# Attention: one running GpSimd sum for four key steps of a half-group, three denominator passes for four, and one block with its value products first

## The chip, the cores and the metric

The kernel runs on one core of one Trainium2 chip. The metric is the device time of one execution in microseconds (us); lower is better. Five engines work side by side: TensorE (PE in the profile; PEld is its weight load), VectorE (DVE), ScalarE (ACT), GpSimd (POOL) and SyncE (SP), whose queue issues the DMAs. They wait for each other on semaphores.

## What is computed

One Flamingo-like layer over 4 batches of 1024 tokens, width 512: cross-attention with 16 heads of 32, then a feed-forward part with a piecewise linear GELU on a grid of 1/256. Cut to the part that the change touches:

```python
scores = jnp.einsum('bhsd,bhtd->bhst', qh, kh) / np.sqrt(D_K)
attn = jax.nn.softmax(scores, axis=-1)
out = jnp.einsum('bhst,bhtd->bhsd', attn, vh)
...
x = x + jnp.tanh(g_xattn[0]) * _L0_xattn_ref(_layernorm(x, axis=-1), ctx_1024, ...)
x = x + jnp.tanh(g_ffn[0]) * _L0_ffn_ref(_layernorm(x, axis=-1), ...)
```

The softmax's denominator is a sum over all 1024 keys of the exponentials. The kernel sums them apart from the value products and divides at the end.

## The kernel before

Three stages follow one another: projections and attention in one block of code (`project_pass`, `attend_pass`), then the output projection (`merge_pass`), then the feed-forward part (`feed_pass`). Only `attend_pass` is changed.

**Half-groups and steps.** Attention runs over 4 batches x 8 half-groups (`HALVES`): a half-group is 4 heads (`GH`) and 512 queries. Each has 8 steps (`KT`), one for each 128 keys: 256 steps in all, in 128 pairs `q`. A step's exponentials, 128 keys x 4 heads x 512 queries in float32, go into one of 4 buffers of `probs` (`PS`).

**PE works in blocks of two steps.** `step(b, s)` of the tensor program does something for even `s` only. In the list `ORDER` it writes 8 score tiles (S, `scores`, L780), for steps s-1 and s, and among them 8 maximum tiles (T, `scores_for_max`, L202), which belong to a half-group that comes later. Then comes one denominator pass (`weigh_ones`, L813) for the pair of steps s-4 and s-3, then the value products (`weigh_v`, L794) of steps s-2 and s-1. I call the block of even step s "block s", counted within a half-group as 2, 4, 6 and 8. Block 8 scores the half-group's last step and the next one's first, and the half-group's third and fourth denominator pass lie in blocks 8 and 10, so block 10 is block 2 of the next.

**The other engines.** ScalarE's `exps` (L708) turns each score tile into exponentials. In front of a step's first tile it waits until the buffer is free: value products done (`pv_done`), and pair added (`sum_done`). After the first step of a half-group it copies the numerator of the one before (`read_numerator`, L714). GpSimd's `add_pair` (L672) adds the two steps of a pair into `psum[q % 2]` once both are there and the denominator pass that last read that buffer is done (`ones_done`). One pass is 4 float32 matmuls by a column of ones, one for each head, 8 records in the profile; four passes accumulate in `den_ps`. VectorE reduces each T tile (`maxima`, L209), and once per half-group it turns the maxima into rows (`turn_maxima`, L213 to L228, in block 4), copies and inverts the denominator (`spread` and `invert`, L733 and L738, behind block 2) and spreads the inverse (`gather`, L742, behind block 4). GpSimd multiplies numerator and inverse (`normalise`, L678) and SyncE stores (L632). SyncE also writes the maxima's rows (L189), which the first score of a half-group waits for (`rows_in`).

**What sets the order.** Every engine's program is written out by hand, without a scheduler; engines run in their own order and meet only in semaphore waits:

```python
def add_pair(b, q):
    pool.wait_ge(ones_done, PAIRS * b + q + 1)
    pool.wait_ge(exp_done, GH * (BSTEPS * b + 2 * q + 2))
...
for q in range(BEFORE):
    add_pair(0, q)
    if q == 2:
        lead.all_stored(pool)
    if q in (2, 3, 4):
        pool.wait_ge(sum_done, q + 3)
        nc.gpsimd.memset(ks[q - 1][STACK:MROWS].bitcast(F32), 1.0).then_inc(rows_set, 1)
```

The three memsets fill two rows of the key buffers of groups 1, 2 and 3, once, at the start of attention; GpSimd does them between its adds. The very last pair is not added (`added`): PE takes both steps of it straight from `probs` (L803).

Of the kernel before, what the change touches and what calls it, by code (L numbers as in the profile page):

```python
# [25 lines left out]
ALU = mybir.AluOpType  # L26
# [66 lines left out]
PS = 4  # L93
ONES_LAG = 4
SPREAD_AT = KT + 2
FIRST_ORDER = "TSTSTSST"
# [483 lines left out]
def attend_pass(nc, lead, block, inputs_read, store_rest, oT):  # L580
    with ExitStack() as ctx:
# [84 lines left out]
        def _(pool):  # L666
            def add_pair(b, q):

                pool.wait_ge(ones_done, PAIRS * b + q + 1)
                pool.wait_ge(exp_done, GH * (BSTEPS * b + 2 * q + 2))  # L670
                slot = 2 * q % PS
                nc.gpsimd.tensor_tensor(psum[q % 2][:], probs[:, slot], probs[:, slot + 1], ALU.add).then_inc(sum_done, 1)  # L672
# [7 lines left out]
            BEFORE = 10  # L680
# [6 lines left out]

            for q in range(BEFORE):
                add_pair(0, q)
                if q == 2:  # L690
                    lead.all_stored(pool)
                if q in (2, 3, 4):
                    pool.wait_ge(sum_done, q + 3)
                    nc.gpsimd.memset(ks[q - 1][STACK:MROWS].bitcast(F32), 1.0).then_inc(rows_set, 1)
                    pool.wait_ge(rows_set, q + 1)
# [4 lines left out]
        def _(act):  # L700
            def exps(b, s):
                for j in range(GH):
                    act.wait_ge(st_done, GH * (BSTEPS * b + s) + j + 1)
                    if j == 0:

                        act.wait_ge(pv_done, BSTEPS * b + s + 1)
                        act.wait_ge(sum_done, PAIRS * b + s // 2 + 1)
# [21 lines left out]
        def _(dve):  # L729
            def spread(b, h):  # L730
                dve.wait_ge(ones_done, PAIRS * b + KT // 2 * (h + 1) + 2)
# [13 lines left out]
            BEFORE = KT + ONES_LAG  # L745
            def step(b, s):
# [8 lines left out]
                if s >= BEFORE and s % KT == BEFORE % KT:  # L755
                    gather(b, (s - BEFORE) // KT)
# [8 lines left out]
        def _(pe):  # L765
# [32 lines left out]
            def weigh_ones(b, q):  # L798
                first, last = q % (KT // 2) == 0, q % (KT // 2) == KT // 2 - 1
# [7 lines left out]
                pe.wait_ge(sum_done, PAIRS * b + q + 3)  # L807
                if isinstance(b, int) and b == 0 and q == 0:
                    pe.wait_ge(pj_free, over)
                if first:  # L810
                    pe.wait_ge(den_read, HALVES * b + q // (KT // 2) + 1)
                for j in range(GH):
                    mm = nc.tensor.matmul(den_ps[j * DH:(j + 1) * DH], ones[:], psum[q % 2][:, j],  # L813
# [12 lines left out]
            def step(b, s):  # L826
# [5 lines left out]
                if s >= ONES_LAG:  # L832
                    weigh_ones(b, (s - ONES_LAG) // 2)
                for v in (s - 2, s - 1):
                    if v >= 0 and exists(b, v, BSTEPS):
                        weigh_v(b, v)

# [791 lines left out]
```

## Time and profile before

| | |
|---|---|
| median of 3 runs | 1966.2 us (1965.26 to 1968.05) |
| the profiled execution | 1967.12 us, of which the span of the profile is 1965.3 us |
| PE busy | 1882.3 us, 96% of the span |
| VectorE busy | 1466.9 us, 75% |
| ScalarE busy | 1065.4 us, 54% |
| GpSimd busy | 974.4 us, 50% |
| mean TensorE clock granted | 0.985 of full |
| first score tile, last denominator record of attention | at 306.7 us, at 1190.8 us |

The profile tells of one execution. A timeline row gives start and duration of an instruction, or of neighbours that it merges (the count behind x), then engine, line, operation, tiles written <- read, and in brackets how long the engine stood idle before it and what ended that. PE's records overlap: a full tile lasts about 0.4 us in the record but the next starts 0.23 us later, so PE's pace is read from starts. Idle time of an engine that others don't wait for costs nothing.

### The profile page before, as it was taken

The numbers are of one execution on the slowest core, as the hardware profiler recorded it, in microseconds if no ns is written. First come the engines' busy times: TensorE is split into PE (matmuls) and PEld (weight loads), VectorE is DVE, ScalarE is ACT, GpSimd is POOL, SyncE is SP. The second block draws the span as 40 slices with busy tenths as digits, with TensorE's granted clock in tenths as the row PEclk, the third lists the DMA queues.
The fourth block names the chain that finished last, engine by engine and source line by source line (L and its number), as shares of the span: only waits on it lengthen the run. The fifth ranks groups of instructions, "written<-read, shape, count | busy, mean of one in ns | idle before, by whom it ended". The sixth has DMA issues, their size and how long they took to land. (4 is left out here: it accounts for less than half of the span.)

```text
span 1965.3 us, 27371 instructions
## 1 busy us (share of the span) xinstructions
PE 1882.3 (96%) x9546; PEld 1246.2 (63%) x9546; DVE 1466.9 (75%) x2499; ACT 1065.4 (54%) x1878; POOL 974.4 (50%) x405
## 2 busy tenths in 40 slices
PE   7999999999999999999999996886999999999997
PEld 5888885544455554455554533664888888888886
DVE  6455666887778877778778733985878988988976
ACT  3222225666666666566666663554655655656654
POOL 1000005776777767776677764982433333333332
PEclk9999999999999999999999998997999999999999
DMA  7658459133322233333331005993010210210210
GB/s 262 218 213 256 186 168 236 36 87 82 86 62 62 59 85 87 87 88 81 87 73 27 13 6 179 345 326 118 1 65 2 65 64 1 65 59 5 65 44 23
DMA packets 120013, 200.00 MB, mean 102 GB/s; under 512 B 10960, under 2 KB 43728, under 8 KB 119888
## 3 DMA queue, kind: packets, MB, share of 16 engines
q1 hardware_dynamic: 119888, 198.48, 35.0%
q8 instruction: 60, 0.98, 0.2%
q14 instruction: 65, 0.53, 0.1%
HBM read 122.43 MB, written 75.50 MB: 101 GB/s over the span
## 5 line engine op out<-in xcount | busy, mean ns | idle before, releaser
L209 DVE TENSOR_REDUCE att_mx<-att_sm 128x1 f32<-128x512 f32 x1024 | 626.8, 682 | 174.7 <-PE att_sm L202 174.7
L672 POOL TENSOR_TENSOR att_psum<-att_probs 128x2048 f32<-128x2048 f32 x127 | 580.9, 4574 | 292.8 <-ACT att_probs L708 292.6
L708 ACT ACTIVATE att_probs<-att_st 128x512 f32<-128x512 f32 x1024 | 522.2, 605 | 274.9 <-PE att_st L780 273.3
L202 PE MATMUL att_sm<-att_ks,att_qs 96*128 96x512 f32 x1024 | 431.6, 423 | 1.0 <-DVE att_mx L209 1.0
L1372 POOL TENSOR_TENSOR ffn_a<-ffn_a,ffn_v 128x512 f32<-128x512 f32 x128 | 219.7, 1717 | 385.9 <-DVE ffn_v L1393 385.9
L780 PE MATMUL att_st<-att_qs,att_ks 98*128 98x512 f32 x1024 | 389.9, 402 | 7.9 <-DMA att_qs<-att_m_rows 2.8
L202 PEld LDWEIGHTS att_sm<-att_ks,att_qs 96*128 96x128 f32 x1024 | 192.8, 188 | 183.8 <-issue 100.6
L794 PE MATMUL att_o<-att_probs,att_vg 128*32 128x512 f32 x2048 | 243.8, 593 | 0.0
L780 PEld LDWEIGHTS att_st<-att_qs,att_ks 98*128 98x128 f32 x1024 | 192.5, 190 | 76.5 <-issue 17.3
L1315 ACT ACTIVATE ffn_g<-ffn_v,ffn_lower_bias 128x512 f32<-128x512 f32 x128 | 92.8, 725 | 235.4 <-DVE ffn_v L1393 235.4
L1526 PE MATMUL ffn_h<-ffn_x_hi,wf_hi 128*128 128x512 f32 x512 | 205.4, 401 | 4.4 <-DVE ffn_x_lo L1447 4.4
L1542 PE MATMUL ffn_acc<-wf_lo,ffn_y 128*128 128x512 f32 x512 | 203.1, 397 | 0.0
L1526 PE MATMUL ffn_h<-ffn_x_lo,wf_hi 128*128 128x512 f32 x512 | 202.5, 395 | 0.0
L1542 PE MATMUL ffn_acc<-wf_hi,ffn_y 128*128 128x512 f32 x512 | 202.4, 395 | 0.0
L1526 PE MATMUL ffn_h<-ffn_x_hi,wf_lo 128*128 128x512 f32 x512 | 201.9, 394 | 0.0
L794 PEld LDWEIGHTS att_o<-att_probs,att_vg 128*32 128x32 f32 x2048 | 66.6, 110 | 154.2 <-issue 115.2
L1403 DVE TENSOR_TENSOR ffn_g<-ffn_g 128x512 f32<-128x512 f32 x128 | 104.7, 818 | 67.3 <-ACT ffn_g L1316 65.9
L813 PE MATMUL att_den<-att_psum,att_ones 128*32 128x512 f32 x1016 | 136.4, 609 | 0.0
L392 POOL TENSOR_TENSOR prj_rstd<-prj_mv,prj_eps_half 128x4 f32<-128x4 f32 x8 | 1.6, 199 | 248.8 <-DVE prj_mv L466 248.8
L1526 PEld LDWEIGHTS ffn_h<-ffn_x_hi,wf_hi 128*128 128x128 f32 x512 | 97.3, 190 | 27.1 <-DVE ffn_x_lo L1447 4.5
L1526 PEld LDWEIGHTS ffn_h<-ffn_x_lo,wf_hi 128*128 128x128 f32 x512 | 96.8, 189 | 24.9
L1526 PEld LDWEIGHTS ffn_h<-ffn_x_hi,wf_lo 128*128 128x128 f32 x512 | 96.9, 189 | 22.6
(136 smaller groups left out, 2668.4 us busy)
## 6 DMA issues: line engine op xcount, KB each, us to landing
att_qs<-q_hi SPq DMA_DIRECT2D x64, 256.0 KB, 9.4
att_ks<-k_hi SPq DMA_DIRECT2D x32, 512.0 KB, 9.6
prj_ct<-in_ctxT SPq DMA_DIRECT2D x8, 1024.0 KB, 9.4
prj_xt<-in_x SPq DMA_DIRECT2D x8, 1024.0 KB, 11.7
k_hi<-prj_kh SPq DMA_DIRECT2D x8, 1024.0 KB, 4.7
k_lo<-prj_kl SPq DMA_DIRECT2D x8, 1024.0 KB, 6.8
v<-prj_vt SPq DMA_DIRECT2D x8, 1024.0 KB, 4.4
att_qs<-q_lo SPq DMA_DIRECT2D x32, 256.0 KB, 7.9
```

The source lines that it names most:

```text
L202: nc.tensor.matmul(self.sm_ps[i % RING][:], self.qs[g][0:STACK, half, j, st * P:(st + 1) * P], self.ks[g][0:STACK, j, th * NT:(th + 1) * N ...
L209: nc.vector.tensor_reduce(self.mx2[h % 2][:, i // SB, i % SB:i % SB + 1], self.sm_ps[i % RING][:], AX_X, ALU.max).then_inc(self.sm_read, 1)
L672: nc.gpsimd.tensor_tensor(psum[q % 2][:], probs[:, slot], probs[:, slot + 1], ALU.add).then_inc(sum_done, 1)
L708: nc.scalar.activation(probs[:, s % PS, j], st_ps[(GH * s + j) % SCORES % RING][:], ACT.Exp, scale=SCALE).then_inc(exp_done, 1)
L780: nc.tensor.matmul(st_ps[i % RING][:], ks[g][0:MROWS, j, kt * P:(kt + 1) * P], qs[g][0:MROWS, half, j], start=True, stop=True).then_inc(st ...
L794: mm = nc.tensor.matmul(o_ps[j * DH:(j + 1) * DH], vg[g][:, kt, j * DH:(j + 1) * DH], probs[:, s % PS, j], start=(kt == 0), stop=(kt == KT ...
L813: mm = nc.tensor.matmul(den_ps[j * DH:(j + 1) * DH], ones[:], psum[q % 2][:, j], start=first, stop=last)
L1315: nc.scalar.activation(g0[:, s % 2], v[:, s % 2], ACT.Gelu, bias=lower_bias[:])
L1372: nc.gpsimd.tensor_tensor(a[:, b], a[:, b], v[:, b], ALU.subtract).then_inc(f_done, 1)
L1403: nc.vector.tensor_tensor(g1[:, b], g1[:, b], g0[:, b], ALU.subtract).then_inc(d_done, 1)
L1526: mm = nc.tensor.matmul(h_ps[s % HB][:], lhsT, rhs, start=(j == 0), stop=(j == len(products) - 1))
L1542: mm = nc.tensor.matmul(acc[t][:], lhsT, rhs, start=(f == 0 and j == 0), stop=(f == KF - 1 and j == len(products) - 1))
```

## The change

GpSimd adds the first four steps of a half-group one by one to one sum: steps 0 and 1 in one add, then step 2 and step 3 each in an add of its own, in place. Steps 4 and 5 and steps 6 and 7 remain pairs. That makes five adds and three denominator passes: none in block 4, the one of steps 0 to 3 in block 6, the one of steps 4 and 5 in block 8, and that of steps 6 and 7 in block 10. In block 8 the value products go first. `gather` moves from behind block 4 to behind block 6, and `normalise` from ahead of the half-group's third add to ahead of its first. ScalarE now waits for a buffer by the count of adds that have read it. The core of the diff:

```diff
+GATHER_AT = KT + 6
+SUMS = 5
+SUM_OF_STEP = (1, 1, 2, 3, 4, 4, 5, 5)
+PASSES = 3
+def sums(step):
+    return SUMS * (step // KT) + SUM_OF_STEP[step % KT]
+def buffer(step):
+    return (PASSES * (step // KT) + max(0, step % KT // 2 - 1)) % 2
@@ add_pair (GpSimd)
-                pool.wait_ge(ones_done, PAIRS * b + q + 1)
-                pool.wait_ge(exp_done, GH * (BSTEPS * b + 2 * q + 2))
-                slot = 2 * q % PS
-                nc.gpsimd.tensor_tensor(psum[q % 2][:], probs[:, slot], probs[:, slot + 1], ALU.add).then_inc(sum_done, 1)
+                e = BSTEPS * b + 2 * q
+                total = psum[buffer(e)]
+                if q % 4 == 1:
+                    for step in (e, e + 1):
+                        pool.wait_ge(exp_done, GH * (step + 1))
+                        pool.wait_ge(sum_done, sums(step - 1) + 2)
+                        nc.gpsimd.tensor_tensor(total[:], total[:], probs[:, step % PS], ALU.add).then_inc(sum_done, 1)
+                else:
+                    pool.wait_ge(ones_done, PASSES * (e // KT) + max(0, q % 4 - 1) + 1)
+                    pool.wait_ge(exp_done, GH * (e + 2))
+                    nc.gpsimd.tensor_tensor(total[:], probs[:, e % PS], probs[:, e % PS + 1], ALU.add).then_inc(sum_done, 1)
@@ GpSimd's program
-            BEFORE = 10
+            BEFORE = 8
...
-                    pool.wait_ge(sum_done, q + 3)
+                    pool.wait_ge(sum_done, sums(2 * q + 1) + 2)
@@ exps (ScalarE)
-                        act.wait_ge(sum_done, PAIRS * b + s // 2 + 1)
+                        if BSTEPS * b + s >= PS:
+                            act.wait_ge(sum_done, sums(BSTEPS * b + s - PS) + 2)
@@ weigh_ones (TensorE)
-                pe.wait_ge(sum_done, PAIRS * b + q + 3)
+                first, last = q % 4 == 1, q % 4 == 3
+                e = BSTEPS * b + 2 * q + 1
+                pe.wait_ge(sum_done, sums(e) + 2)
...
-                    mm = nc.tensor.matmul(den_ps[j * DH:(j + 1) * DH], ones[:], psum[q % 2][:, j],
+                    mm = nc.tensor.matmul(den_ps[j * DH:(j + 1) * DH], ones[:], psum[buffer(e)][:, j],
@@ step (TensorE)
-                if s >= ONES_LAG:
-                    weigh_ones(b, (s - ONES_LAG) // 2)
+                q = (s - ONES_LAG) // 2
+                if q >= 0 and q % 4 in (1, 3):
+                    weigh_ones(b, q)
                 for v in (s - 2, s - 1):
                     if v >= 0 and exists(b, v, BSTEPS):
                         weigh_v(b, v)
+                if q >= 0 and q % 4 == 2:
+                    weigh_ones(b, q)
```

Three places show how instructions move; a row is a line, an operation and its tiles, and what it waits for. First GpSimd from the start of attention, before (L672 is an add, L694 a memset, L678 `normalise`):

```order
L672 TENSOR_TENSOR att_psum0<-att_probs 128x2048 [waits att_exp_done,att_ones_done]
L672 TENSOR_TENSOR att_psum1<-att_probs 128x2048 [waits att_exp_done,att_ones_done]
L672 TENSOR_TENSOR att_psum0<-att_probs 128x2048 [waits att_exp_done,att_ones_done]
L694 MEMSET att_ks1 2x4096 [waits att_q_stored,att_sum_done,att_v_stored,att_k_stored]
L672 TENSOR_TENSOR att_psum1<-att_probs 128x2048 [waits att_exp_done,att_ones_done,att_rows_set]
L694 MEMSET att_ks2 2x4096 [waits att_sum_done]
L672 TENSOR_TENSOR att_psum0<-att_probs 128x2048 [waits att_exp_done,att_ones_done,att_rows_set]
L694 MEMSET att_ks3 2x4096 [waits att_sum_done]
L672 TENSOR_TENSOR att_psum1<-att_probs 128x2048 [waits att_exp_done,att_ones_done,att_rows_set]
L672 TENSOR_TENSOR att_psum0<-att_probs 128x2048 [waits att_exp_done,att_ones_done]
```

and now (L695 is an add of two new steps, L691 one in place, L717 a memset, L701 `normalise`):

```order
L695 TENSOR_TENSOR att_psum0<-att_probs 128x2048 [waits att_exp_done,att_ones_done]
L691 TENSOR_TENSOR att_psum0<-att_psum0,att_probs 128x2048 [waits att_sum_done,att_exp_done] x2
L695 TENSOR_TENSOR att_psum1<-att_probs 128x2048 [waits att_exp_done,att_ones_done]
L717 MEMSET att_ks1 2x4096 [waits att_q_stored,att_sum_done,att_v_stored,att_k_stored]
L695 TENSOR_TENSOR att_psum0<-att_probs 128x2048 [waits att_exp_done,att_ones_done,att_rows_set]
L717 MEMSET att_ks2 2x4096 [waits att_sum_done]
L695 TENSOR_TENSOR att_psum1<-att_probs 128x2048 [waits att_exp_done,att_ones_done,att_rows_set]
L717 MEMSET att_ks3 2x4096 [waits att_sum_done]
L691 TENSOR_TENSOR att_psum1<-att_psum1,att_probs 128x2048 [waits att_sum_done,att_exp_done,att_rows_set]
L691 TENSOR_TENSOR att_psum1<-att_psum1,att_probs 128x2048 [waits att_sum_done,att_exp_done]
L695 TENSOR_TENSOR att_psum0<-att_probs 128x2048 [waits att_exp_done,att_ones_done]
```

The memsets stand behind the same pairs as before, but the adds between them have become more: before the third memset there were five adds, now there are six, and the two in-place adds of the second half-group stand directly behind it.

Then PE at the end of a block 8, before:

```order
L202 MATMUL att_sm2<-att_ks2,att_qs2 128x512 [waits att_sm_read]
L780 MATMUL att_st0<-att_qs1,att_ks1 128x512 [waits att_exp_done]
L202 MATMUL att_sm0<-att_ks2,att_qs2 128x512 [waits att_sm_read]
L813 MATMUL att_den<-att_psum0,att_ones 32x512 [waits att_sum_done]
L813 MATMUL att_den<-att_psum0,att_ones 32x512 x3
L794 MATMUL att_o<-att_probs,att_vg1 32x512 [waits att_exp_done]
L794 MATMUL att_o<-att_probs,att_vg1 32x512 x3
L794 MATMUL att_o<-att_probs,att_vg1 32x512 [waits att_exp_done]
L794 MATMUL att_o<-att_probs,att_vg1 32x512 x3
```

and now:

```order
L218 MATMUL att_sm2<-att_ks2,att_qs2 128x512 [waits att_sm_read]
L804 MATMUL att_st0<-att_qs1,att_ks1 128x512 [waits att_exp_done]
L218 MATMUL att_sm0<-att_ks2,att_qs2 128x512 [waits att_sm_read]
L818 MATMUL att_o<-att_probs,att_vg1 32x512 [waits att_exp_done]
L818 MATMUL att_o<-att_probs,att_vg1 32x512 x3
L818 MATMUL att_o<-att_probs,att_vg1 32x512 [waits att_exp_done]
L818 MATMUL att_o<-att_probs,att_vg1 32x512 x3
L838 MATMUL att_den<-att_psum1,att_ones 32x512 [waits att_sum_done]
L838 MATMUL att_den<-att_psum1,att_ones 32x512 x3
```

The value products (L794, now L818) went ahead of the denominator pass (L813, now L838). And the end of a block 4, before:

```order
L202 MATMUL att_sm0<-att_ks2,att_qs2 128x512 [waits att_sm_read]
L780 MATMUL att_st1<-att_qs1,att_ks1 128x512 [waits att_exp_done]
L202 MATMUL att_sm1<-att_ks2,att_qs2 128x512 [waits att_sm_read]
L813 MATMUL att_den<-att_psum0,att_ones 32x512 [waits att_den_read,att_sum_done]
L813 MATMUL att_den<-att_psum0,att_ones 32x512 x3
L794 MATMUL att_o<-att_probs,att_vg1 32x512 [waits att_exp_done]
L794 MATMUL att_o<-att_probs,att_vg1 32x512 x3
L794 MATMUL att_o<-att_probs,att_vg1 32x512 [waits att_exp_done]
L794 MATMUL att_o<-att_probs,att_vg1 32x512 x3
```

and now:

```order
L218 MATMUL att_sm0<-att_ks2,att_qs2 128x512 [waits att_sm_read]
L804 MATMUL att_st1<-att_qs1,att_ks1 128x512 [waits att_exp_done]
L218 MATMUL att_sm1<-att_ks2,att_qs2 128x512 [waits att_sm_read]
L818 MATMUL att_o<-att_probs,att_vg1 32x512 [waits att_exp_done]
L818 MATMUL att_o<-att_probs,att_vg1 32x512 x3
L818 MATMUL att_o<-att_probs,att_vg1 32x512 [waits att_exp_done]
L818 MATMUL att_o<-att_probs,att_vg1 32x512 x3
```

The pass is gone from block 4. In all 32 of the 128 passes are gone from PE, and 32 adds have come to GpSimd's 127.

Last VectorE around block 4, before (L228 ends `turn_maxima`, L742 is `gather`, L733 `spread`):

```order
L733 STREAM_TRANSPOSE att_den<-att_den 128x512 [waits att_o_done,att_ones_done]
L738 RECIPROCAL att_inv<-att_den 128x16 [waits att_inv_done,att_den_read]
L209 TENSOR_REDUCE att_mx_1<-att_sm 128x1 [waits att_sm_done] x8
L213 TENSOR_REDUCE att_m_sum<-att_mx_1 128x16 [waits att_sm_read]
L214 TENSOR_REDUCE att_m_sum<-att_mx_1 128x16
L215 TENSOR_REDUCE att_m_parts<-att_mx_1 128x16
L223 TENSOR_REDUCE att_m_parts<-att_m_sum 128x16 [waits att_m_sum_done]
L228 STREAM_TRANSPOSE att_m_rows<-att_m_parts 128x32 [waits att_rows_in,att_m_lo_done,att_m_hi_done]
L742 STREAM_TRANSPOSE att_den<-att_inv 128x512 [waits att_inv_short]
L209 TENSOR_REDUCE att_mx_0<-att_sm 128x1 [waits att_sm_done] x24
```

and now (L244, L766 and L757):

```order
L757 STREAM_TRANSPOSE att_den<-att_den 128x512 [waits att_o_done,att_ones_done]
L762 RECIPROCAL att_inv<-att_den 128x16 [waits att_inv_done,att_den_read]
L225 TENSOR_REDUCE att_mx_1<-att_sm 128x1 [waits att_sm_done] x8
L229 TENSOR_REDUCE att_m_sum<-att_mx_1 128x16 [waits att_sm_read]
L230 TENSOR_REDUCE att_m_sum<-att_mx_1 128x16
L231 TENSOR_REDUCE att_m_parts<-att_mx_1 128x16
L239 TENSOR_REDUCE att_m_parts<-att_m_sum 128x16 [waits att_m_sum_done]
L244 STREAM_TRANSPOSE att_m_rows<-att_m_parts 128x32 [waits att_rows_in,att_m_lo_done,att_m_hi_done]
L225 TENSOR_REDUCE att_mx_0<-att_sm 128x1 [waits att_sm_done] x8
L766 STREAM_TRANSPOSE att_den<-att_inv 128x512 [waits att_inv_short]
L225 TENSOR_REDUCE att_mx_0<-att_sm 128x1 [waits att_sm_done] x16
```

Between `turn_maxima` and `gather` there are now the eight reductions of a block.

## Rows read from the trace of the kernel before

**Rows 1.** Stretches: length, busy us of PE, PEld, DVE, ACT, POOL, clock, DMA share, GB/s

```profile
399.00:1141.00 742.00, 739.05 (x4321) 372.70 (x4320) 585.38 (x1081) 455.71 (x892) 527.67 (x135) 1.00 0.32 71
```

**Rows 2.** Timeline of PE, block 4: start, duration, engine, line, operation, count

```profile
815.13 0.50 PE L202 MATMUL att_sm<-att_ks,att_qs 96*128 96x512 f32 x1
...
819.24 1.07 PE L813 MATMUL att_den<-att_psum,att_ones 128*32 128x512 f32 x8
820.13 1.90 PE L794 MATMUL att_o<-att_probs,att_vg 128*32 128x512 f32 x16
821.96 0.50 PE L202 MATMUL att_sm<-att_ks,att_qs 96*128 96x512 f32 x1
```

**Rows 3.** Timeline of GpSimd: adds of one half-group, with the regime's first and last

```profile
399.02 4.59 POOL L672 TENSOR_TENSOR att_psum<-att_probs 128x2048 f32<-128x2048 f32 x1 [2.45 <-ACT att_probs L708]
...
811.29 4.58 POOL L672 TENSOR_TENSOR att_psum<-att_probs 128x2048 f32<-128x2048 f32 x1 [2.44 <-ACT att_probs L708]
818.12 4.57 POOL L672 TENSOR_TENSOR att_psum<-att_probs 128x2048 f32<-128x2048 f32 x1 [2.24 <-ACT att_probs L708]
822.64 1.29 POOL L678 TENSOR_TENSOR att_o_fin<-att_o_raw,att_den 128x512 f32<-128x512 f32 x1
...
1141.18 4.57 POOL L672 TENSOR_TENSOR att_psum<-att_probs 128x2048 f32<-128x2048 f32 x1 [2.46 <-ACT att_probs L708]
```

**Rows 4.** Timelines of VectorE, ScalarE and SyncE's queue in and behind block 4

```profile
815.67 4.88 DVE L209 TENSOR_REDUCE att_mx<-att_sm 128x1 f32<-128x512 f32 x8 [1.03 <-PE att_sm L202]
...
821.18 0.21 DVE L228 STREAM_TRANSPOSE att_m_rows<-att_m_parts 128x32 f32<-128x32 f32 x1
821.31 0.67 DVE L742 STREAM_TRANSPOSE att_den<-att_inv 128x512 f32<-128x512 f32 x1
822.50 4.88 DVE L209 TENSOR_REDUCE att_mx<-att_sm 128x1 f32<-128x512 f32 x8 [0.51 <-PE att_sm L202]
...
815.91 4.06 ACT L708 ACTIVATE att_probs<-att_st 128x512 f32<-128x512 f32 x8 [2.77 <-PE att_st L780]
...
824.10 0.41 SPq L632 DMA_DIRECT2D oT<-att_o_fin  x1
```

**Rows 5.** Timeline of PE, very first block, which has no denominator pass

```profile
314.38 1.92 PE L794 MATMUL att_o<-att_probs,att_vg 128*32 128x512 f32 x16
316.24 0.50 PE L202 MATMUL att_sm<-att_ks,att_qs 96*128 96x512 f32 x1
```

**Rows 6.** Timeline of GpSimd at the start of attention

```profile
334.35 4.55 POOL L672 TENSOR_TENSOR att_psum<-att_probs 128x2048 f32<-128x2048 f32 x1
338.96 3.51 POOL L694 MEMSET att_ks<- 2x4096 f32 x1
344.09 4.58 POOL L672 TENSOR_TENSOR att_psum<-att_probs 128x2048 f32<-128x2048 f32 x1 [1.62 <-ACT att_probs L708]
```

**Rows 7.** SyncE's queue and PE around the one long wait at the start

```profile
322.52 7.61 SPq L189 DMA_DIRECT2D att_qs<-att_m_rows  x4
...
335.03 0.64 PE L780 MATMUL att_st<-att_qs,att_ks 98*128 98x512 f32 x1 [2.76 <-DMA att_qs<-att_m_rows]
```

**Rows 8.** The stretch behind that wait, one near the end, with the columns of rows 1

```profile
335.03:341.08 6.05, 6.05 (x31) 2.68 (x31) 2.08 (x3) 2.28 (x4) 5.99 (x2) 0.72 1.05 207
1165.00:1173.00 8.00, 7.69 (x33) 2.33 (x32) 1.68 (x3) 4.34 (x9) 4.98 (x2) 0.79 0.01 2
```

**Rows 9.** Timeline of PE, a block of the last half-groups, without maximum tiles

```profile
1151.85 0.96 PE L780 MATMUL att_st<-att_qs,att_ks 98*128 98x512 f32 x3
...
1155.42 1.07 PE L813 MATMUL att_den<-att_psum,att_ones 128*32 128x512 f32 x8
...
1158.13 0.97 PE L780 MATMUL att_st<-att_qs,att_ks 98*128 98x512 f32 x3
```

**Rows 10.** Groups of GpSimd's instructions: count, busy us, mean ns, idle before

```profile
L672 POOL TENSOR_TENSOR att_psum<-att_probs 128x2048 f32<-128x2048 f32 x127 | 580.9, 4574 | 292.8 <-ACT att_probs L708 292.6
L1372 POOL TENSOR_TENSOR ffn_a<-ffn_a,ffn_v 128x512 f32<-128x512 f32 x128 | 219.7, 1717 | 385.9 <-DVE ffn_v L1393 385.9
```

More of the change, by code:

```diff
@@ L730, in spread @@
             def spread(b, h):
-                dve.wait_ge(ones_done, PAIRS * b + KT // 2 * (h + 1) + 2)
+                dve.wait_ge(ones_done, PASSES * (HALVES * b + h + 1) + 2)
                 dve.wait_ge(o_done, HALVES * b + h + 1)
@@ L743, in gather @@
                                     inv[:].broadcast_to([P, NT // DH, DH])).then_inc(inv_done, 1)
-            BEFORE = KT + ONES_LAG
+            BEFORE = GATHER_AT
             def step(b, s):
@@ L754, in step @@
                     invert(b, (s - SPREAD_AT) // KT)
-                if s >= BEFORE and s % KT == BEFORE % KT:
-                    gather(b, (s - BEFORE) // KT)
+                if s >= GATHER_AT and s % KT == GATHER_AT % KT:
+                    gather(b, (s - GATHER_AT) // KT)
             for s in range(BEFORE):
@@ L798, in weigh_ones @@
             def weigh_ones(b, q):
-                first, last = q % (KT // 2) == 0, q % (KT // 2) == KT // 2 - 1
                 if not added(b, q):
@@ L806, in weigh_ones @@
                     return
-                pe.wait_ge(sum_done, PAIRS * b + q + 3)
-                if isinstance(b, int) and b == 0 and q == 0:
+                first, last = q % 4 == 1, q % 4 == 3
+                e = BSTEPS * b + 2 * q + 1
+                pe.wait_ge(sum_done, sums(e) + 2)
+                if isinstance(b, int) and b == 0 and q == 1:
                     pe.wait_ge(pj_free, over)
                 if first:
-                    pe.wait_ge(den_read, HALVES * b + q // (KT // 2) + 1)
+                    pe.wait_ge(den_read, HALVES * b + q // 4 + 1)
                 for j in range(GH):
-                    mm = nc.tensor.matmul(den_ps[j * DH:(j + 1) * DH], ones[:], psum[q % 2][:, j],
+                    mm = nc.tensor.matmul(den_ps[j * DH:(j + 1) * DH], ones[:], psum[buffer(e)][:, j],
                                           start=first, stop=last)
```

## The prediction

> **What bounds the kernel now.** I read the stretches first, then PE's timeline, then those of the engines that PE could wait for. In the even part of attention PE is busy 739.05 of 742.00 us at the full clock, 2.4 GHz, while VectorE works 79%, GpSimd 71% and ScalarE 61% of it [rows 1]. So PE's own program sets the time there. The adds show the regime: from 399.02 to 1141.18 lie 27 half-groups, 27.49 us each [rows 3]. PE's timeline of a block 4 shows what a denominator pass is worth: block start 815.13, pass 819.24, value products 820.13, next block 821.96, so 6.83 us in all, with 4.11 us for the 16 tiles [rows 2]. The first block of attention has no pass: there value products start at 314.38 and the next block at 316.24, 1.86 us, against 821.96 - 819.24 = 2.72 us with one [rows 2, 5]. **A pass is worth 0.86 us of PE.** Blocks 2, 4 and 6 last 6.83 us, so block 8 has 27.49 - 20.49 = 7.00 us.
>
> GpSimd's timeline shows slack: an add runs 4.57 to 4.59 us, starts 2.99 us after its block (818.12 against 815.13) when the fourth exponential tile is there, and ends long before its pass, one block later [rows 2, 3]. That slack is what the change spends.
>
> **What is removed.** One pass in each of 32 half-groups. If nothing else changed that would be 32 x 0.86 = 27.5 us. A half-group would last 26.63 us.
>
> **What is added: GpSimd's load.** Five adds and a normalisation: 5 x 4.574 + 1.29 = 24.2 us of 26.63 [rows 3, 10]. It fits, so GpSimd's sum doesn't set the pace; its chain may. Count from the first add's start, 2.99 us into block 2. Steps 2 and 3 are added in place, each behind the add before. A normalisation that waits on nothing new starts at 822.64, as the add of 818.12 + 4.57 ends; a memset that waits for the add before it starts at 338.96, 0.06 us after that add's end, 334.35 + 4.55 = 338.90 [rows 3, 6]. So the chain takes 3 x 4.574 + 2 x 0.06 = 13.84 us. The exponentials are no limit: ScalarE has all eight tiles of a block 815.91 + 4.06 - 815.13 = 4.84 us after its start [rows 2, 4], and step 2 is needed 7.6 us after the start of block 2, step 3 when block 4 is well under way.
>
> PE asks for this sum in block 6, behind 16 tiles: 6.83 + (6.83 - 0.86) + 4.11 = 16.91 us after block 2's start, 13.92 us after the first add's. From GpSimd's end to an engine that waited for it the nearest row has 0.17 us: normalisation ended at 823.93, store issued at 824.10 [rows 3, 4]. No row shows GpSimd releasing PE; bounds are 0 (an engine can't start ahead of it) and 0.17 with another such gap for each in-place add, 0.5 in all. I take 0.17: 13.84 + 0.17 = 14.01, so **PE waits 0.09 us** in each block 6. Bounds: 0 and 0.4 us. Steady gain: 0.86 - 0.09 = 0.77 us.
>
> The later adds catch up. The add of steps 4 and 5 follows at once and ends some 18.5 us after the first add's start; the one of steps 6 and 7 can't start before block 8 is 2.99 us old, 19.7 us after it. The passes of both come behind them by 2 us or more, with or without value products first: that reordering I cost at nothing, hidden by PE's own work, which is the same either way. If the add of steps 4 and 5 were later by over 2 us, it would be what saves a wait. The last add ends 24.2 us, normalisation 25.5 us after the first add's start, 1.1 us before the next half-group's first add: a cover that is thin, and costs what is missing if it goes. ScalarE's new buffer waits come clear too, the tightest (step 6, which waits for the add of step 2) by some 3.5 us.
>
> **VectorE in the short block 4.** Its reductions and the turning of the maxima end at 821.18 + 0.21 = 821.39. The next block's first maximum tile reached it at 822.50, and would come 0.86 us earlier, 821.64. So 0.25 us is left, because `gather` (0.67 us at 821.31) is moved on; left there it would have cost about 0.4 us [rows 4]. In block 6, 6.83 us long, it falls where 1.9 us are idle. Cost nothing; if the turn ran 0.3 us longer, PE's third tile ring would feel it.
>
> **The start, where the cover is gone.** In the first half-group PE waits for the maxima's rows until 335.03, whatever it saved before: they were sent from 322.52 on, and that moment doesn't move [rows 7]. Gain 0. In the second the three memsets of 3.51 us stand among the adds, the third now between the first add and the in-place ones. First add 344.09 to 348.67, memset from 348.73 to 352.24, two adds to 361.50, with the handover 361.67 [rows 6]. PE asks at 344.09 + 13.92 = 358.01: **3.66 us of waiting**, less 0.86 gained: 2.8 us lost. The clock comes on top. Behind the wait of 2.76 us at 335.03 the granted clock of 6.05 us was 0.72: about 3.4 us of it at 1.2 GHz, 1.7 us lost [rows 7, 8]. A wait of 3.66 us should do that again. The Trainium skill ("TensorE: Matmul & The Clock Gate", Part 1) says that the clock is halved once PE has idled and comes back after sustained work, which the 0.72 agrees with. Together -4.5 us, bounds -2.8 and -6 (the value of such a stretch twice over is excluded by nothing but has no row).
>
> **The end.** Blocks without maximum tiles ask for the pass 3.57 us after their start, not 4.11, and last 6.28 us [rows 9]. In the last half-group but one PE waits 0.54 us more than usual: gain 0.23. In the last, block 2 fell into 8 us at a clock of 0.79, 1.7 us lost [rows 8]; so long a block hides the chain, or, if the clock holds, PE's wait takes the 1.7 us's place: gain about 0.86 either way. Together 1.1, bounds -1 and 2.
>
> **Sum**: 28 x 0.77 = 21.6, -4.5, +1.1: 18.2 us. The profiled execution, 1967.12 us, would come to 1948.9; it stands 0.9 us above the median of the runs, so the forecast is **1948.0 us** (-0.9%).
>
> **Rivals.**
> (a) *The handovers are slower than I take them.* At the upper bound, 0.4 us in each block 6, the gain is 28 x 0.46 = 12.9 -4.5 +1.1 = 9.5, time 1956.7. For it: the chain is 0.08 us short of PE's request, so each tenth counts 2.8 us. Against: all gaps in the trace are below 0.2 us. Chance 0.12.
> (b) *No clock loss and no waits in block 6*: 28 x 0.86 = 24.1 - 2.8 + 1.7 = 23.0, time 1943.2. Chance 0.12.
> (c) *Slower: the in-place adds are longer than the others.* Place: steps 2 and 3, with PE waiting in block 6. The gain of 28 half-groups must fall from 21.6 to 3.4 us, 0.65 us each: it decides from 4.90 us for an in-place add on (+7%). Elsewhere in this kernel an in-place add of 512 columns takes 1.717 us against 1.29 us for `normalise` [rows 3, 10]; by that ratio, 1.33, an in-place add lasts 6.10 us, PE waits 3.1 us in each block 6, and the time is about 1966 + 28 x 2.3 + 10 = 2040 us. Against: that slow one runs beside other work of VectorE, and 127 adds here kept to 4.574 us on the mean although VectorE was busy 79% of the time. Chance 0.07. The Trainium skill ("GPSIMD Engine Reference", Specifications) says that the engine shares its memory interface with VectorE and is held up by those of VectorE's instructions that use two ports or have two inputs in SBUF; VectorE's in attention have one input, and the even adds agree. By that rule in-place adds should stay at 4.57 us, and the forecast stands.
> (d) *The short block 4 gives its 0.86 us back*, VectorE or the score ring being late by more than its 0.25 us: time 1966 to 1971 with the loss at the start. For it: PE already waits for VectorE now and then. Against: the slack just worked out. Chance 0.07, half of it slower by over 0.2%.
> That the passes aren't gone can't be: the order of PE has 32 fewer of them.
>
> **Numbers.** The forecast's own case has 0.62, with 1944 to 1952 from its bounds. The range must take in (b) and most of (a): **1942 to 1957**. A difference of 0.2%, 3.9 us, is about what a measurement can tell from none. Faster by more: 0.62 + 0.12 + 0.12, and a little of (d): 0.87. Same: 0.04. Slower: (c) and part of (d): 0.09.
>
> **What would show it.** PE's timeline: no denominator record in block 4, half-groups of 26.7 us in place of 27.49, block 4 about 5.97 us; a wait of 0.1 us ahead of the pass in block 6 released by GpSimd; in-place adds of 4.57 us, 0.06 us apart; one wait of 3.7 us near 361 us, with a lower clock behind it. Wrong would be: in-place adds above 4.9 us, a half-group above 27.4 us, or a wait of ScalarE on GpSimd.

## The result and the profile after

The changed kernel takes 1956.71 us (median of 6 runs, 1953.41 to 1959.98) against 1967.34 us for the kernel before (6 runs), a ratio of 0.9944 with a 95% interval of 0.9933 to 0.9955. That is 10.6 us less, where 18.2 us were forecast. The profiled execution took 1956.12 us with a span of 1954.3 us, 11.0 us below that of the span before.

The long even stretch comes first; the columns are those of [rows 1]. The three rows under it are places that come up below.

```profile
403.51:1128.28 724.77, 717.40 (x4104) 365.33 (x4103) 585.91 (x1081) 455.75 (x891) 651.79 (x163) 1.00 0.33 72
310.40:318.79 8.39, 8.39 (x32) 4.82 (x31) 5.79 (x9) 4.73 (x9) 4.63 (x2) 0.59 0.79 227
361.00:367.00 6.00, 4.92 (x27) 1.54 (x28) 0.18 (x1) 0.00 (x0) 5.51 (x2) 0.66 0.00 0
1163.35:1173.68 10.33, 8.69 (x37) 2.40 (x33) 0.00 (x0) 4.03 (x8) 10.19 (x4) 0.69 0.00 0
```

From the first add of the fourth half-group to that of the thirty-first there are 724.77 us where there were 742.16: 26.84 us for each of 27 half-groups against 27.49 [rows 3]. GpSimd now works 90% of the time (651.79 of 724.77 us), PE no longer 99.6% but 99.0%. One half-group on GpSimd's timeline, with L695 an add of two new steps, L691 one in place and L701 the normalisation:

```profile
803.53 1.28 POOL L701 TENSOR_TENSOR att_o_fin<-att_o_raw,att_den 128x512 f32<-128x512 f32 x1
806.01 4.58 POOL L695 TENSOR_TENSOR att_psum<-att_probs 128x2048 f32<-128x2048 f32 x1 [1.20 <-ACT att_probs L732]
810.73 9.33 POOL L691 TENSOR_TENSOR att_psum<-att_psum,att_probs 128x2048 f32<-128x2048 f32 x2
...
832.85 4.59 POOL L695 TENSOR_TENSOR att_psum<-att_probs 128x2048 f32<-128x2048 f32 x1 [1.19 <-ACT att_probs L732]
```

Between 806.01 and 832.85 lie 26.84 us. The in-place adds are as short as the others: two take 9.33 us, with the gap between them. But the first of them starts at 810.73, 0.14 us after its predecessor's end (806.01 + 4.58 = 810.59), not 0.06. Both end at 820.06. What PE does then:

```profile
809.85 0.50 PE L218 MATMUL att_sm<-att_ks,att_qs 96*128 96x512 f32 x1
...
813.95 1.92 PE L818 MATMUL att_o<-att_probs,att_vg 128*32 128x512 f32 x16
815.81 0.50 PE L218 MATMUL att_sm<-att_ks,att_qs 96*128 96x512 f32 x1
...
820.12 1.06 PE L838 MATMUL att_den<-att_psum,att_ones 128*32 128x512 f32 x8
...
820.12 0.16 PEld L838 LDWEIGHTS att_den<-att_psum,att_ones 128*32 128x32 f32 x8 [0.45 <-POOL att_psum L691]
```

Block 4 runs from its first tile of the maxima (L218) at 809.85 to that of block 6 at 815.81, 5.96 us, and has value products only (813.95, L818). Block 6's denominator pass (L838) is handed over at 820.12, so 4.31 us in, where 4.11 was the rule [rows 2]. The weight load's row names GpSimd's in-place add as what ended the wait. (Its 0.45 us contain the 0.25 us that stand there without any wait.) GpSimd's end to PE's start is 0.06 us.

At the start of attention, GpSimd first, with L717 the memset, then PE:

```profile
344.53 4.60 POOL L695 TENSOR_TENSOR att_psum<-att_probs 128x2048 f32<-128x2048 f32 x1
349.20 3.51 POOL L717 MEMSET att_ks<- 2x4096 f32 x1
352.78 9.24 POOL L691 TENSOR_TENSOR att_psum<-att_psum,att_probs 128x2048 f32<-128x2048 f32 x2
361.98 4.54 POOL L695 TENSOR_TENSOR att_psum<-att_probs 128x2048 f32<-128x2048 f32 x1
...
376.28 4.58 POOL L695 TENSOR_TENSOR att_psum<-att_probs 128x2048 f32<-128x2048 f32 x1 [1.20 <-ACT att_probs L732]
...
334.68 0.50 PE L804 MATMUL att_st<-att_qs,att_ks 98*128 98x512 f32 x1 [0.72 <-DMA att_qs<-att_m_rows]
...
339.26 0.50 PE L218 MATMUL att_sm<-att_ks,att_qs 96*128 96x512 f32 x1
...
358.42 0.80 PE L804 MATMUL att_st<-att_qs,att_ks 98*128 98x512 f32 x1 [2.33 <-ACT att_probs L732]
...
362.08 1.94 PE L838 MATMUL att_den<-att_psum,att_ones 128*32 128x512 f32 x8 [2.44 <-POOL att_psum L691]
363.79 2.56 PE L818 MATMUL att_o<-att_probs,att_vg 128*32 128x512 f32 x16
366.28 0.50 PE L218 MATMUL att_sm<-att_ks,att_qs 96*128 96x512 f32 x1
```

The first in-place add of the second half-group stands behind the third memset, at 352.78, and the sum is complete at 362.02. PE waits 2.33 us for ScalarE first, whose buffers GpSimd had not given back, and then 2.44 us for the sum. The clock fell: 0.66 on the mean between 361 and 367 us (first fence), and from the value products at 363.79 to the next tile at 366.28 it is 2.49 us where 1.83 is usual [rows 2].

Ahead of that the first half-group had gained time. Its early blocks ran at a mean clock of 0.59 from 310.40 on (first fence), so PE came late to the wait for the maxima's rows, waited 0.72 us there (334.68) where the kernel before waited 2.76 [rows 7], and the next block began at 339.26, where it was 341.08 before [rows 8]: 1.8 us gained. So the second half-group lost 6.5 us, not the 4.7 that the mark at 376.28 shows. The change alone doesn't explain the clock at 310.40: the repeated run of the same program, below, kept the full clock there.

At the end, GpSimd, then PE:

```profile
1159.09 9.25 POOL L691 TENSOR_TENSOR att_psum<-att_psum,att_probs 128x2048 f32<-128x2048 f32 x2
...
1182.14 1.26 POOL L701 TENSOR_TENSOR att_o_fin<-att_o_raw,att_den 128x512 f32<-128x512 f32 x1 [8.09 <-DVE att_den L766]
...
1163.35 0.96 PE L804 MATMUL att_st<-att_qs,att_ks 98*128 98x512 f32 x3
...
1168.40 1.93 PE L838 MATMUL att_den<-att_psum,att_ones 128*32 128x512 f32 x8 [1.42 <-POOL att_psum L691]
1170.11 3.64 PE L818 MATMUL att_o<-att_probs,att_vg 128*32 128x512 f32 x16
```

The last half-group's sum is done at 1168.34, and PE, idle for 1.42 us, takes the pass then. The block from 1163.35 to 1173.68 lasts 10.33 us, against 6.28 us for such a block with a pass [rows 9]; its clock was 0.69 on the mean. The same places of the kernel before, the first add of the third half-group and the last normalisation:

```profile
371.55 4.57 POOL L672 TENSOR_TENSOR att_psum<-att_probs 128x2048 f32<-128x2048 f32 x1 [2.45 <-ACT att_probs L708]
...
1193.36 1.26 POOL L678 TENSOR_TENSOR att_o_fin<-att_o_raw,att_den 128x512 f32<-128x512 f32 x1 [5.84 <-DVE att_den L742]
```

With these marks the 11.0 us between the two profiled executions split up as follows:

| stretch | before | after | gain | forecast |
|---|---|---|---|---|
| up to the third half-group's first add | 371.55 | 376.28 | -4.7 | -4.5 |
| 28 half-groups, to the thirty-first's first add | 769.63 | 752.00 | 17.6 | 21.6 |
| from there to the last normalisation | 52.18 | 53.86 | -1.7 | 1.1 |
| the rest | 771.94 | 772.16 | -0.2 | 0 |

### The profile page after: what moved, and what is told of

Its sections match the earlier page's. It is cut to its first block and busy times, and to the rows that moved or that the text cites. A ratio compares the mean times of both kernels' runs of the same rounds, so it can differ in the third digit from the quotient of the medians.

```text
span 1954.3 us, 26923 instructions
## 1 busy us (share of the span) xinstructions
PE 1861.4 (95%) x9290; PEld 1239.4 (63%) x9290; DVE 1468.4 (75%) x2499; ACT 1065.9 (55%) x1878; POOL 1120.7 (57%) x437
## 5 line engine op out<-in xcount | busy, mean ns | idle before, releaser
L695 POOL TENSOR_TENSOR att_psum<-att_probs 128x2048 f32<-128x2048 f32 x95 | 435.0, 4579 | 123.1 <-ACT att_probs L732 123.0
L218 PE MATMUL att_sm<-att_ks,att_qs 96*128 96x512 f32 x1024 | 431.5, 423 | 1.0 <-DVE att_mx L225 1.0
L218 PEld LDWEIGHTS att_sm<-att_ks,att_qs 96*128 96x128 f32 x1024 | 193.4, 189 | 182.4 <-issue 89.7
L691 POOL TENSOR_TENSOR att_psum<-att_psum,att_probs 128x2048 f32<-128x2048 f32 x64 | 293.9, 4592 | 9.4 <-POOL att_psum L691 0.4
L818 PE MATMUL att_o<-att_probs,att_vg 128*32 128x512 f32 x2048 | 247.6, 601 | 0.0
L818 PEld LDWEIGHTS att_o<-att_probs,att_vg 128*32 128x32 f32 x2048 | 60.3, 110 | 137.4 <-issue 87.4
```

Of the source, the lines that this page charges most:

```text
L218: nc.tensor.matmul(self.sm_ps[i % RING][:], self.qs[g][0:STACK, half, j, st * P:(st + 1) * P], self.ks[g][0:STACK, j, th * NT:(th + 1) * N ...
L691: nc.gpsimd.tensor_tensor(total[:], total[:], probs[:, step % PS], ALU.add).then_inc(sum_done, 1)
L695: nc.gpsimd.tensor_tensor(total[:], probs[:, e % PS], probs[:, e % PS + 1], ALU.add).then_inc(sum_done, 1)
L818: mm = nc.tensor.matmul(o_ps[j * DH:(j + 1) * DH], vg[g][:, kt, j * DH:(j + 1) * DH], probs[:, s % PS, j], start=(kt == 0), stop=(kt == KT ...
```

## The experiments

The first four runs below shared a chip and the runs of the kernel before, the next four another set, and the last two a third. Ratios are against that kernel, with 95% intervals.

| run | median us | before, us | ratio |
|---|---|---|---|
| the change again | 1956.60 | 1967.59 | 0.9939 [0.9926, 0.9953] |
| e1, pass behind the value products in block 6 | 1942.82 | 1967.59 | 0.9868 [0.9853, 0.9883] |
| e2, memsets spread | 1949.28 | 1967.59 | 0.9899 [0.9884, 0.9915] |
| e3, both | 1940.48 | 1967.59 | 0.9860 [0.9845, 0.9875] |
| e4, pass first in block 8 | 1956.31 | 1967.19 | 0.9945 [0.9931, 0.9958] |
| e5, gather back | 1955.84 | 1967.19 | 0.9943 [0.9929, 0.9957] |
| e6, gather back in e3 | 1945.58 | 1967.19 | 0.9887 [0.9872, 0.9902] |
| e7, pass left out of the kernel before | 1940.21 | 1967.19 | 0.9860 [0.9845, 0.9875] |
| e8, normalisation back | 1961.19 | 1967.15 | 0.9970 [0.9958, 0.9981] |
| e9, memsets spread in the kernel before | 1967.39 | 1967.15 | 1.0003 [0.9994, 1.0012] |

**The change again.** 

> The changed kernel once more, beside which the others of this call are read. About 10.6 us under the kernel before (ratio 0.9946). Both theories: half-groups of 26.84 us, PE waiting for GpSimd ahead of the pass in block 6, one long wait in the second half-group and one in the last.

It came out at 1956.60 us, 11.0 below the kernel before. It is what e1 to e3 are compared with. The second half-group, GpSimd's first add of it and of the next, then PE's pass:

```profile
346.86 4.57 POOL L695 TENSOR_TENSOR att_psum<-att_probs 128x2048 f32<-128x2048 f32 x1 [3.10 <-ACT att_probs L732]
...
379.90 4.57 POOL L695 TENSOR_TENSOR att_psum<-att_probs 128x2048 f32<-128x2048 f32 x1 [1.21 <-ACT att_probs L732]
...
364.37 1.93 PE L838 MATMUL att_den<-att_psum,att_ones 128*32 128x512 f32 x8 [2.93 <-POOL att_psum L691]
```

Here the early blocks kept the full clock, and PE waited 3.62 us for the maxima's rows. The second half-group lasts 33.04 us, 5.6 more than before (344.09 to 371.55). PE takes the pass 3.59 us after it would have asked (346.86 + 13.92 = 360.78), and the 5.86 us behind 364.37 had a mean clock of 0.50, which is 2.9 us lost: 3.59 - 0.86 + 2.9 = 5.6. In e4, e5 and e8, whose start is the same program but for the place of one pass, `gather` or `normalise`, this half-group lasts 32.98, 32.83 and 32.67 us.

**e1: the pass of steps 0 to 3 goes behind the value products too.**

```diff
-                if q >= 0 and q % 4 in (1, 3):
+                if q >= 0 and q % 4 == 3:
                     weigh_ones(b, q)
...
-                if q >= 0 and q % 4 == 2:
+                if q >= 0 and q % 4 in (1, 2):
                     weigh_ones(b, q)
```

> The denominator pass of steps 0 to 3 goes behind the value products in block 6 too, so PE asks for the sum 1.83 us later. Theory (PE waits for GpSimd's chain of three adds: 0.2 us in every block 6, and several us with a lowered clock in the second and in the last half-group): the 0.2 us goes, half-groups fall from 26.84 to 26.63 us (28 x 0.2 = 5.6 us); in the second half-group the wait ahead of the pass, 2.4 us, shrinks to under 1; the waits of the last two half-groups (0.65 and 1.42 us and a lowered clock behind them) go, 2 to 4 us. Together 9 to 12 us under the changed kernel. Rival (the short block 4 is limited by VectorE, and the chain only seems to be waited for): half-groups stay at 26.8 us and at most 3 us are gained.

1942.82 us, 13.8 us under the change. GpSimd's timeline (two first adds), PE's in a block 6, and PE's pass in the second half-group:

```profile
1067.23 4.57 POOL L695 TENSOR_TENSOR att_psum<-att_probs 128x2048 f32<-128x2048 f32 x1 [1.19 <-ACT att_probs L732]
...
1093.85 4.58 POOL L695 TENSOR_TENSOR att_psum<-att_probs 128x2048 f32<-128x2048 f32 x1 [1.20 <-ACT att_probs L732]
...
1081.13 1.92 PE L818 MATMUL att_o<-att_probs,att_vg 128*32 128x512 f32 x16
1082.87 1.04 PE L838 MATMUL att_den<-att_psum,att_ones 128*32 128x512 f32 x8
...
363.51 1.06 PE L838 MATMUL att_den<-att_psum,att_ones 128*32 128x512 f32 x8 [1.11 <-POOL att_psum L691]
```

From 1067.23 to 1093.85 are 26.62 us, within 0.01 us of 27.49 - 0.86: the half-group is shorter than before by what a pass is worth. Value products and pass follow each other at 1081.13 and 1082.87 without a wait. In the second half-group 1.11 us of waiting for GpSimd are left, and at the end none. So PE did wait for the chain of adds in each block 6, and the rival, VectorE in the short block 4, is out. The gain is some 2 us above the expected band. Against the trace of the repeated change, 6.4 us of it lie in the 28 half-groups, 4.8 ahead of them and 3.2 behind: the waits at both ends, which had lowered clocks around them, are shorter or gone.

**e2: two of the memsets in pieces, spread over later half-groups.** The first stays where it was.

```diff
+            PIECES = {3: (2, 0), 6: (2, 1), 7: (2, 2), 10: (2, 3), 11: (3, 0), 14: (3, 1), 15: (3, 2), 18: (3, 3)}
+            def piece(q):
+                g, j = PIECES[q]
+                pool.wait_ge(sum_done, sums(2 * q + 1) + 2)
+                nc.gpsimd.memset(ks[g][STACK:MROWS, j].bitcast(F32), 1.0).then_inc(rows_set, 1)
+                pool.wait_ge(rows_set, 4 * (g - 2) + j + 4)
...
                         add_pair(b, q)
+                    if b == 0 and q in PIECES:
+                        piece(q)
...
-                if q in (2, 3, 4):
+                if q == 2:
...
-                    pe.wait_ge(rows_set, 2 + g)
+                    pe.wait_ge(rows_set, (2, 3, 7, 11)[g])
```

> The second and third memset of the key buffers' rows are cut into four pieces each and laid into GpSimd's gaps of the following half-groups. Theory (the three memsets push the in-place adds of the second half-group behind PE's request): the long wait near 358 to 362 us and the lowered clock behind it go, the second half-group lasts about 27 us, 4 to 6 us under the changed kernel; steady half-groups and the end are as before. Rival (the loss at the start is of another kind, the clock or the DMA of the maxima's rows): under 1.5 us.

1949.28 us, 7.3 us under the change. GpSimd at the second half-group, and PE's pass there:

```profile
345.77 4.58 POOL L695 TENSOR_TENSOR att_psum<-att_probs 128x2048 f32<-128x2048 f32 x1 [4.76 <-ACT att_probs L744]
350.49 9.33 POOL L691 TENSOR_TENSOR att_psum<-att_psum,att_probs 128x2048 f32<-128x2048 f32 x2
...
364.41 0.95 POOL L708 MEMSET att_ks<- 2x1024 f32 x1
...
359.87 1.07 PE L850 MATMUL att_den<-att_psum,att_ones 128*32 128x512 f32 x8 [0.16 <-POOL att_psum L691]
```

The in-place adds now stand directly behind the first add (345.77, 350.49), and PE waits 0.16 us at its pass instead of 2.33 and 2.44 us at two places, or 0.39 and 2.93 us in the repeated change. A piece takes 0.95 us (364.41). The loss in the second half-group was the memsets' doing.

**e3: both.** 

> Both edits in one kernel: pass behind the value products in block 6, memsets spread. Theory: the gains add where they don't overlap (the pass's part of the wait in the second half-group counts once): 12 to 15 us under the changed kernel, 23 to 26 us under the kernel before. Rival: no more than the larger of the two alone.

1940.48 us, 16.1 us under the change and 27.1 under the kernel before: the fastest version. Two first adds on GpSimd's timeline:

```profile
1089.93 4.58 POOL L695 TENSOR_TENSOR att_psum<-att_probs 128x2048 f32<-128x2048 f32 x1 [1.19 <-ACT att_probs L744]
...
1116.56 4.58 POOL L695 TENSOR_TENSOR att_psum<-att_probs 128x2048 f32<-128x2048 f32 x1 [1.20 <-ACT att_probs L744]
```

Half-groups last 26.63 us. The sum of the single gains, 21.1 us, is 5 us more than that of both. Most of that is the wait in the second half-group, which is in each: the third half-group begins at 379.90 in the repeated change and 4.8, 7.3 and 8.8 us earlier in e1, e2 and e3.

**e4: one part undone, the pass first in block 8 again.**

```diff
-                if q >= 0 and q % 4 in (1, 3):
+                if q >= 0 and q % 4 in (1, 2, 3):
                     weigh_ones(b, q)
...
-                if q >= 0 and q % 4 == 2:
-                    weigh_ones(b, q)
```

> Undoes one part of the change: in block 8 the denominator pass of steps 4 and 5 goes ahead of the value products again. Theory (the add of steps 4 and 5 ends 2.5 us before PE would ask in that order, and the work is the same): half-groups stay at 26.84 us, time within 2 us of the changed kernel. Rival (value products first is what made three passes pay): PE waits for GpSimd in every block 8, half-groups of 27 us or more.

1956.31 us, no difference that can be measured. The half-group:

```profile
621.11 4.59 POOL L695 TENSOR_TENSOR att_psum<-att_probs 128x2048 f32<-128x2048 f32 x1 [1.19 <-ACT att_probs L732]
...
647.94 4.58 POOL L695 TENSOR_TENSOR att_psum<-att_probs 128x2048 f32<-128x2048 f32 x1 [1.19 <-ACT att_probs L732]
```

26.83 us. The reordering that the change makes in block 8 does nothing there that can be measured; e1 shows that block 6 is where it belongs.

**e5: another part undone, gather behind block 4 again.** The edit is `GATHER_AT = KT + 4`.

> Undoes another part: gather goes back behind block 4. Theory (VectorE has 0.25 us left there, gather takes 0.67): the reductions of block 6 start 0.4 us late, PE reaches the end of its tiles 0.4 us late, but 0.2 us of that lies in the wait for GpSimd that is there anyway: half-groups of about 27.05 us, 5 to 8 us slower than the changed kernel. Rival (the ring of three maximum tiles swallows the delay): no change.

1955.84 us: a miss, there is no difference. VectorE behind block 4 (L766 is gather), and PE's block 6 with its pass:

```profile
817.75 0.67 DVE L766 STREAM_TRANSPOSE att_den<-att_inv 128x512 f32<-128x512 f32 x1
818.35 4.84 DVE L225 TENSOR_REDUCE att_mx<-att_sm 128x1 f32<-128x512 f32 x8
...
817.54 0.50 PE L218 MATMUL att_sm<-att_ks,att_qs 96*128 96x512 f32 x1
...
821.88 1.06 PE L838 MATMUL att_den<-att_psum,att_ones 128*32 128x512 f32 x8
```

The reductions of block 6 do start late: at 818.35, where 818.08 would be usual (0.54 us behind the tile of 817.54), and PE's pass is 4.34 us into the block. But in the change it is 4.31 us, because of the wait for GpSimd. The reductions are only 0.27 us late, PE 0.23 us, and all but 0.03 us of that lies inside that wait.

**e6: the same in e3, where no such wait is left.** 

> The same on the version with the pass behind the value products and the memsets spread, where no wait for GpSimd hides anything. Theory: the full 0.4 us shows, half-groups of 27.05 us against 26.63, 11 to 14 us slower than that version (1940.5 us), so about 1953. Rival: no change, 1940.

1945.58 us, 5.1 us above e3; 11 to 14 had been expected. The half-group:

```profile
614.37 4.59 POOL L695 TENSOR_TENSOR att_psum<-att_probs 128x2048 f32<-128x2048 f32 x1 [1.20 <-ACT att_probs L744]
...
641.25 4.57 POOL L695 TENSOR_TENSOR att_psum<-att_probs 128x2048 f32<-128x2048 f32 x1 [1.22 <-ACT att_probs L744]
```

26.88 us against 26.63. So the direction holds and moving gather does pay, but with 0.25 us per half-group, not 0.42. The rows of e5 show why the estimate was too high: the next reductions start at 818.35, 0.07 us before the record of `gather` ends (817.75 + 0.67 = 818.42), and the estimate had added whole records. Over 28 half-groups 0.25 us would be 7 us; the medians, of runs on different chips, differ by 5.1.

**e7: the value of a pass by itself.** The kernel before, in which PE leaves out the pass of each half-group's first pair, so that the denominators lack steps 0 and 1; gather moves as in the change.

```diff
                 pe.wait_ge(sum_done, PAIRS * b + q + 3)
+                if q % (KT // 2) == 0:
+                    pe.sem_inc(ones_done, 1)
+                    return
```

> The kernel before, four pair sums as they were, but PE leaves out the denominator pass of the first pair of each half-group (its share is missing from the denominators), and gather moves as in the change. It prices a pass of PE with nothing added on GpSimd. Theory (a pass is worth 0.86 us of PE's time): half-groups of 26.63 us, 24 to 28 us under the kernel before. Rival (part of it is given back to VectorE or ScalarE): half-groups above 26.8 us.

1940.21 us, 27.0 us under the kernel before. Two first adds:

```profile
624.48 4.58 POOL L673 TENSOR_TENSOR att_psum<-att_probs 128x2048 f32<-128x2048 f32 x1
...
651.13 4.57 POOL L673 TENSOR_TENSOR att_psum<-att_probs 128x2048 f32<-128x2048 f32 x1
```

26.65 us. A pass is worth 27.49 - 26.65 = 0.84 us in each half-group, and e3, which computes the whole denominator, reaches the same ratio, 0.9860.

**e8: normalisation ahead of the third add again.** The edit is `BEFORE = 10` in GpSimd's program.

> Undoes the move of normalise: it goes back ahead of the half-group's third add (that of steps 4 and 5). Theory (that add then ends 1.3 us later, still over 1 us ahead of PE's request behind the value products, and the next add waits for ScalarE anyway): half-groups stay at 26.84 us, time within 2 us of the changed kernel. Rival (the chain of five adds has no room for it): a wait in block 8 and half-groups of 27 us or more.

1961.19 us (7 runs, 1956.78 to 1961.55), 4.6 us above the change's median (4.4 us above that of its repetition): a miss. GpSimd's half-group, and ScalarE in a block 8:

```profile
621.18 4.59 POOL L695 TENSOR_TENSOR att_psum<-att_probs 128x2048 f32<-128x2048 f32 x1 [2.58 <-ACT att_probs L732]
...
648.14 4.56 POOL L695 TENSOR_TENSOR att_psum<-att_probs 128x2048 f32<-128x2048 f32 x1 [2.58 <-ACT att_probs L732]
...
614.18 2.07 ACT L732 ACTIVATE att_probs<-att_st 128x512 f32<-128x512 f32 x4 [0.29 <-POOL att_psum L695]
```

The half-group has 26.96 us, 0.12 more; over 28 that is 3.4 us. The wait is not PE's for a sum but ScalarE's for a buffer: the tiles of the next half-group's first step wait at 614.18 for the add of steps 4 and 5 (L695), which the normalisation has pushed back by 1.3 us. The trace is of the fastest of the seven executions, 1956.78 us; what made the others slower than that was not traced, so these 3.4 us are the part whose cause is shown.

**e9: e2's edit in the kernel before.** 

> The kernel before with the memsets spread as in e2. Theory (the memsets only hurt where the chain of in-place adds stands behind them; with four pair sums GpSimd was at most 0.5 us late): within 2 us of the kernel before, 1967. Rival (spreading them is worth its 7 us by itself): 1960.

1967.39 us against 1967.15. Spread memsets are worth nothing that can be measured (the interval ends 1.2 us under the kernel before) without the chain behind them.

## Why the prediction was right or wrong

The time was forecast at 1948.0 us within 1942 to 1957; it is 1956.7, inside the range near its upper end. The direction holds, and so do the value of a pass, GpSimd's load and the place of the wait. The gain was 10.6 us for 18.2. Between the two traces 7.2 us are missing, 4.0 in the half-groups, most of it the wait in block 6, and 2.8 at the end. The start was mis-sized too, but in the profiled execution chance covered it. The other 1.5 us of the forecast's 8.7 lie between traces and medians: 0.9 us were taken off because the profiled execution of before stood above the median of three runs, and that of the change lies 0.6 us under its own median.

- **What bounds it, and the value of a pass.** Right. 0.86 us were read from two blocks; e7 gives 0.84 us and e3 0.86 us (27.49 - 26.63).
- **GpSimd's load fits, its chain is what matters.** Right: it works 90% of the time and between the two ends PE waits for it in block 6 alone.
- **PE waits 0.09 us in block 6.** The mechanism is right, the size was the first error. Measured 0.20 us: PE asked 13.91 us after the first add (13.92 forecast), but the chain took 14.05 us and not 13.84, mostly since an in-place add starts 0.14 us behind the add whose sum it reads, not the 0.06 us of the memset that I took its gap from (0.17 us for two gaps; the adds themselves were 0.04 us longer). The handover to PE, 0.06 us, was shorter than the 0.17 us taken. The gain per half-group, 0.64 us for 0.77, lacks 3.5 us over the 28, and the third half-group, with 27.23 us in this trace, another 0.4 us. What held that one up by 0.4 us, in the repeated change too (27.19 us), was not settled.
- **The start, -4.5 us.** That -4.7 came out is luck. The first half-group was put at 0 because the rows' moment doesn't move; in the profiled execution it gained 1.8 us, and the second half-group lost 6.5. In the four other traces of this start (the repeated change, e4, e5, e8) the second half-group lost 5.2 to 5.6 us. There the wait was forecast well, 3.59 us for 3.66 in the repeated change, and the clock behind it was the term mis-sized: 2.9 us for 1.7. e2 and e9 show that memsets and chain together cause the wait. The buffers of ScalarE had been called clear by 3.5 us at the tightest, and a wait of ScalarE on GpSimd had been named as a sign of being wrong. It came in the second half-group, where PE waited 2.33 us through it in the profiled execution and 0.39 in the repeated change. The 3.5 us were counted for the steady part, without memsets.
- **The end, +1.1 us.** The second error, and not only one of size. I expected PE's wait in the last half-group to take the place of the time lost to a lowered clock in the trace of before. It came with a lowered clock of its own: 1.42 us of waiting and a block of 10.33 us. Result -1.7 us, and -1.6 in the repeated change. In e1 and e3 no wait for GpSimd is left there.
- **Block 8's order costs nothing**: right (e4). **VectorE's quarter of a microsecond in block 4**: right, its first reduction of block 6 came 0.24 us after VectorE was free; the price of leaving gather there was put too high (0.4 us; e6 gives 0.25). **Normalisation's place**: I named its cover as thin on GpSimd, and ahead of the third add it would hold ScalarE up (e8).
- **The rivals.** (a), handovers slower than taken, is the nearest: its place is right, at half its price, but the handover was the faster part and the gaps the slower. That its time, 1956.7 us, is the measured one is chance, as it has 0.4 us of waiting in block 6 and a gain at the end, and neither was there. (b), no waits in block 6 and no clock loss, isn't what happened. e1, without the waits in block 6, came to 1942.82 us, close to the 1943.2 of (b); e3, which is also rid of the wait in the second half-group that (b) kept, to 1940.48. (c), longer in-place adds, is out: 64 of them had a mean of 4.592 us against 4.579 us for the other 95. The Trainium skill ("GPSIMD Engine Reference", Specifications) has GpSimd contend with VectorE's instructions in a two-port mode or with two inputs in SBUF. The trace agrees so far as it can, since VectorE's in attention have one input and the adds beside them kept to 4.58 and 4.59 us. (d), the short block gives its gain back, is out by e1 and e7.

## What to carry to other kernels

Work taken off the bounding engine and laid on one with slack pays as long as the longest dependent chain of the other ends before the bounding engine asks; the busy share says nothing of that. Where request and chain meet within a few tenths of a microsecond, as here in block 6, look for independent work of the bounding engine to put ahead of the request: it cost nothing and gave 13.8 us, more than the change itself, under half of it in the steady half-groups and the rest at both ends. And lay out start and end separately: one-off work on the newly loaded engine (here two memsets among the adds) cost 7 us, though it is free in the kernel before. A single trace of such a place can mislead, as the start of the first one did here; a second trace of the same kernel showed it.

## What the runs showed of the hardware

An add of GpSimd that waits for the add before it, whose result it reads, started 0.14 us behind it, a memset that waited for an add 0.06 us behind. Why the two differ no run here shows. Both gaps are small, but three adds and two such gaps stood 28 times against a slack of 0.08 us.

Behind the wait for the maxima's rows at the start, the loss to the clock wasn't the same from run to run. In the kernel before 6.05 us had a mean of 0.72 [rows 8]; in the repeated change and in e3:

```profile
336.16:343.00 6.84, 6.84 (x27) 3.09 (x31) 2.08 (x3) 2.28 (x4) 6.78 (x2) 0.51 1.05 206
```

```profile
335.46:342.00 6.54, 6.54 (x33) 3.01 (x34) 2.08 (x3) 2.87 (x5) 5.82 (x3) 0.74 1.06 208
```

PE had idled 3.62 us ahead of the first and 3.58 us ahead of the second, nearly the same. At 0.51 nearly the whole stretch ran at 1.2 GHz, (1 - 0.51) x 6.84 = 3.4 us lost; at 0.74 it is 1.7 us. The same holds for the short wait of 0.99 us for VectorE near 308.6 us, at the start of attention: behind it the clock fell to 0.59 over 8.39 us in the change's first trace (first fence), and stayed at 1.00 until 318 us in that of the repeated change. What decides between such cases, no run here shows. Such differences are of the size of the spread among one kernel's runs here (1953.4 to 1960.0 us for the change), though I did not trace that spread to them.
